# Decoder layer: the next group's self-attention scores moved ahead of the values

## The diff under test

On TensorE, in step k = 1, `self_S(g + 1)` is issued behind the first half's scores and before the values, and no longer behind the output product. The other engines' orders are the same.

```diff
                         pe.wait_ge(s["r1_done"], g + 2)
                         gate_logits(g)
+                    if k == 1 and more(g):
+                        self_S(g + 1)
                     if p or q:
                         wait(pe, s["OT_kept"], cnt - 2)
...
                         combine()
-                    if k == 1 and more(g):
-                        self_S(g + 1)
                     if k == 2 and more(g):
                         self_PV(g + 1)
```

## What the kernel has to compute

```python
x = layernorm(x + self_attention(x))          # S = (x Wq)(x Wk)^T / sqrt(128), causal, softmax, times x Wv
o = cross_attention(layernorm(x) * g, context)  # 16 heads, 121 keys with the null key
x = layernorm(x + layernorm(o @ Wout) * g_out)
x = layernorm(x + experts(x))                 # top 2 of 8, capacity 2560
```

## Where the time went without the edit

| what | us |
|---|---|
| median of 3 runs | 1255.55 (1255.43 to 1255.56) |
| the profiled execution's own time | 1255.44 |
| span of the profile | 1253.4 |
| TensorE busy with matmuls | 1146.4 (91% of the span) |
| VectorE busy | 955.1 (76%) |
| ScalarE busy | 734.0 (59%) |
| GpSimd busy | 735.2 (59%) |

### One profiled run, no edit

The page is one execution under the profiler, slowest core; times in us unless marked ns, Lnnn a source line. Parts: engine busy times, 40 slices in busy tenths (PEclk is TensorE's granted clock), DMA queues, the critical chain, the costliest instruction groups (busy, mean ns, idle before and its releaser), DMA issues.

```text
span 1253.4 us, 28302 instructions
## 1 busy us (share of the span) xinstructions
PE 1146.4 (91%) x9635; PEld 966.0 (77%) x9635; DVE 955.1 (76%) x2174; ACT 734.0 (59%) x1262; POOL 735.2 (59%) x817
## 2 busy tenths in 40 slices
PE   5999999999999999999999999999997999999910
PEld 4788888888888888888888888888874688888810
DVE  4778787879797887878797978878786377777647
ACT  3666767676666667676767667676664233333317
POOL 5334465647465655656564746556566377777755
PEclk9999999999999999999999999999998999999965
DMA  6760310101010101101010101010001223332338
GB/s 204 271 189 19 88 40 19 47 17 41 13 41 17 37 25 29 38 16 38 20 46 17 41 16 38 24 30 19 7 23 34 75 76 105 89 94 80 94 135 286
DMA packets 68644, 79.51 MB, mean 63 GB/s; under 512 B 15092, under 2 KB 50845, under 8 KB 68602
## 3 DMA queue, kind: packets, MB, share of 16 engines
q1 hardware_dynamic: 59386, 61.95, 16.3%
q0 software_dynamic: 9216, 17.01, 4.1%
HBM read 38.57 MB, written 42.45 MB: 65 GB/s over the span
## 4 chain that ended last, share of the span: by engine, by line
PE 67%; DVE 14%; issue 9%; POOL 4%; DMA 3%; ACT 2%; POOLq 0%; SPq 0%; DVEq 0%; ACTq 0%
PE ps_work L1360 8%; PE ps_turned L1248 8%; PE ps_scores L1332 8%; PE ps_values L1346 7%; POOL result_rows L641 4%; PE ps_values L1252 3%; PE ps_work L1252 3%; PE ps_values L1254 3%; PE ps_values L1253 3%; PE ps_work L1254 3%; PE ps_work L1253 3%; PE ps_turned L1252 2%; DVE top L980 2%; PE ps_turned L1254 2%; PE ps_turned L1253 2%
## 5 line engine op out<-in xcount | busy, mean ns | idle before, releaser
L545 POOL TENSOR_TENSOR P<-P,rec 128x968 f32<-128x968 f32 x128 | 230.9, 1804 | 180.1 <-DVE rec L999 179.9
L641 POOL DMA_INDIRECT result_rows<-kT,qT x160 | 157.4, 984 | 72.4 <-issue 47.9
L980 DVE TENSOR_REDUCE top<-ps_scores 128x8 f32<-128x968 f32 x128 | 147.7, 1154 | 65.6 <-PE ps_scores L1332 62.0
L717 ACT ACTIVATE P<-shifted,rn 128x968 f32<-128x968 f32 x128 | 140.7, 1100 | 87.0 <-DVE shifted L983 85.5
L995 DVE TENSOR_REDUCE total<-P 128x8 f32<-128x968 f32 x128 | 148.1, 1157 | 29.1 <-ACT P L717 25.6
L551 POOL DMA_INDIRECT routed_rows<-routed,slot x120 | 122.7, 1022 | 70.1 <-DVE slot L1042 38.0
L983 DVE TENSOR_TENSOR shifted<-ps_scores,top 128x968 f32<-128x968 f32 x128 | 149.3, 1167 | 5.5
L1332 PE MATMUL ps_scores<-kT,qT 64*128 64x121 f32 x2048 | 148.0, 284 | 1.7 <-DVE shifted L983 0.9
L1346 PE MATMUL ps_values<-PT,V 121*64 121x128 f32 x2048 | 143.4, 280 | 5.6 <-ACT PT L669 5.3
L1248 PE MATMUL ps_turned<-ident,P 128*121 128x128 f32 x1024 | 143.8, 284 | 2.2 <-POOL P L545 2.2
L669 ACT ACTIVATE PT<-ps_turned 121x1024 f32<-121x1024 f32 x128 | 130.4, 1019 | 16.9 <-PE ps_turned L1248 15.0
(11 more groups left out here) (242 smaller groups left out, 2375.1 us busy)
## 6 DMA issues: line engine op xcount, KB each, us to landing
routed_rows<-unused SPq DMA_DIRECT2D x20, 524.0 KB, 7.1
qT<-routed_rows SPq DMA_DIRECT2D x40, 262.0 KB, 2.7
qT<-result_rows SPq DMA_DIRECT2D x16, 512.0 KB, 4.6
xT<-in_xT_dram SPq DMA_DIRECT2D x16, 256.0 KB, 2.7
x_raw<-in_x_dram SPq DMA_DIRECT2D x16, 256.0 KB, 2.7
result_rows<-zeros SPq DMA_DIRECT2D x8, 512.0 KB, 6.3
result_rows<-x SPq DMA_DIRECT2D x16, 256.0 KB, 2.3
out_dram<-P SPq DMA_DIRECT2D x16, 256.0 KB, 3.7
```

What stands on the lines that cost most here:

```text
L545: pool.tensor_tensor(part, part, rec[half][:].unsqueeze(2).broadcast_to([T, HH, KEYS]), ALU.mult).then_inc(s["probs_normed"], 1)
L641: pool.indirect_dma_start(out=ys_d, out_offset=bass.IndirectOffsetOnAxis(ap=xg[u % RING][:, r, D:D + 1].bitcast(I32), axis=0), in_=yg[u % ...
L717: nc.scalar.activation(P[k % 2][:, HH * half:HH * (half + 1), :].rearrange("p h j -> p (h j)"), shifted[half][:].rearrange("p b h j -> p ( ...
L980: chain.link(v.tensor_reduce(top[:], scores, AX_X, ALU.max))
```

## A guess before measuring

The prediction took the second step's path as the bound: TensorE without a gap, then VectorE's scaling and mask, then the exponential and next values. 15 x 0.24 = 3.6 us slower gave 1259.1 us, range 1257.0 to 1260.8.

## Timing with the edit

The edit hardly moved the run time (+0.3%).

| what | before | after |
|---|---|---|
| median of 20 runs, us | 1255.56 (1254.48 to 1256.92) | 1259.12 (1257.16 to 1260.55) |
| ratio to before | | 1.003, 95% interval 1.0024 to 1.0036 |
| span of the profile, us | 1253.4 | 1256.0 |
| TensorE busy with matmuls, us | 1146.4 | 1147.0 |

The account below looks back on a forecast made before the run.

Parts of the forecast that it names:

- the product would end about 0.90 us later: TensorE, second step of each group: no idle time before the values, so `scaled` starts at about 395.15 instead of 394.25 us.
- The strongest way to no slowdown: TensorE: self-attention scores cost say 0.75 instead of 0.91 us behind the first half's scores; `sS` about 0.06 us late, 1256.5 us.
- the mask would start 0.21 to 0.30 us later: VectorE, second step: `sS` must follow `scaled`, which before ran hidden inside the wait; 0.21 to 0.30 us in each group.
- the delay is exposed down to the next step's values: Behind `sS`: the exponential had waited 1.63 us for VectorE, and TensorE's next values wait 0.46 us for ScalarE behind it.
- the later copy of V and first exponential have room: Second step: later values delay only the copy of V and the first exponential, which have room before VectorE's sums.
- 15 groups at 0.24 us: The forecast's sum: the delay of `sS` in the second step, 15 x 0.24 = 3.6 us, slower.

## Review

### Why the prediction was right

Main cause, shown: on VectorE the scaling of the output product stands ahead of the mask of the self-attention scores. In the old order it ran inside the wait for those scores; in the new order it runs after its own, longer wait, and pushes the mask and all that follows back by 0.2 us in each of the 14 groups that have a product in this step (a group takes 58.10 instead of 57.90 us). That is about 2.8 us of the 3.56 us measured (interval 3.0 to 4.5 us, from the ratio 1.0024 to 1.0036 of 1255.56). Most of the rest is in the first group, which has no product there and is held by the late values instead, 0.72 us by the trace: 3.5 us together.

- The prediction said that the product would end about 0.90 us later, since TensorE had no idle time ahead of it. VectorE's wait for the product went from 0.69 to 1.59 us. TensorE's run from the first half's scores to the end of the product and the self-attention scores took 5.36 us in the old order and 5.37 us in the new one. The strongest way to no slowdown, that the scores would cost less in their new place, did not come.
- It said that the mask would start 0.21 to 0.30 us later, priced by how soon an instruction behind another scaling had started (0.20 us), up to the scaling's duration (0.29 us). Counted from the first half's scores, the mask starts 0.22 us later (5.38 to 5.60 us). The lower price was the right one: 0.21 us from the start of the scaling to the start of the mask. The Trainium skill, Perfetto Trace Analysis, section Optimizing Scalar/DVE Operations, says that the write-acknowledgement half of a profiled instruction's data-access overhead overlaps with the next instruction; the trace agrees in that 0.08 us of the scaling's profiled duration lie beside the mask (0.29 less 0.21), while no row shows that this part is the acknowledgement.
- It said that the delay is exposed down to the next step's values. The distance from the mask to those values stayed (7.84 and 7.83 us), the values still waited 0.46 us for ScalarE, and a group takes 58.10 instead of 57.90 us.
- It said that the later copy of V and first exponential have room. In the 14 groups they have: that exponential ends at 396.72 us (395.63 + 1.09), and the sum that reads it starts at 398.02 us. In the first group they have not. It has no product that TensorE works on while V is copied, and the weighted sum waited 1.16 us instead of 0.22 us; from the first half's scores to the third step's values it took 12.21 us instead of 11.49 us. With the self-attention scores put between the values and the product, the values are on time and the product is late: the first group took 11.49 us again, the other groups lost their 0.2 us as before, and the kernel took 1257.69 us, 2.93 us over the kernel before.

That VectorE's order is the cause, and not the move on TensorE as such, is shown from both sides. With the move kept and the mask put in front of the scaling, the kernel took 1247.95 us, 6.81 us less than before the change, with 57.40 us per group by its trace (two neighbouring `self_S` start at 389.45 and 446.85 us). And one additional multiply of 0.20 us behind the scaling was free in the old order (1254.97 against 1254.76 us, ratio 0.9993 to 1.0012), while in the new order a group took 58.30 instead of 58.10 us with it, and the kernel 5.98 us more than the kernel before, where the change alone took 3.56 us more.

The mechanism was right, but that the forecast of 1259.1 us meets the measured 1259.12 us is luck. Its sum was 15 groups at 0.24 us, 3.6 us. The runs show 14 groups at 0.20 us, 2.8 us: the prediction counted the first group too, having taken a wait at the program's start for that group's, and set the price a little high. And they show 0.72 us in the first group from the late values, which it put at nothing. The two errors nearly cancel. Without that loss the time would have been about 1258.4 us, also inside the range of 1257.0 to 1260.8 us.

What stays open is smaller: the two profiled executions differ by only 2.6 us in span (1253.4 and 1256.0). From the first group's scores to those of the fifteenth the later profile is 3.15 us longer (44.46 to 852.99 and 44.16 to 855.84 us), but the start and the part behind are shorter by 0.30 and 0.25 us. One profile of each kernel does not show whether that comes from the change.

### What to carry to other kernels

Producing a result earlier helps only if its consumer can take it earlier: look at what stands in front of the consumer in its engine's own order, and ask whether the move makes that wait longer. Here the scores were ready 3.4 us before VectorE's mask began (393.29 to 396.71 us in the trace): for 1.6 us of these VectorE was at work on the first half's scores, and for 1.59 us it stood waiting for a product that the same move had made later. An instruction that runs in another's wait is free only as long as that wait stands behind it, and when the order changes on the producing engine, look whether the order on the consuming engine is to be changed with it. Here both changes together gained 6.81 us where the first alone lost 3.56 us. Look at the first pass of a software pipeline by itself, too: work that covers a wait in every later pass can be missing there, as the product was in the first group.

### What the runs showed of the hardware

In the new order VectorE idled for 1.59 us in front of the scaling, although the mask behind it had its scores long before: TensorE began them at 392.13 us and its next work at 393.04 us, and the mask ran at 396.71 us. The Trainium skill, PSUM — Partial Sum Buffer, section Engine vs sequencer instructions, calls VectorE's queue strictly first in, first out; the trace agrees, as nothing overtook the waiting instruction for 1.59 us.
